# Epsilon as a third triple in the aggregation of LayerNorm's statistics

**Trace summary.** The page is one execution under the profiler, slowest core; times in us unless marked ns, Lnnn a source line. Parts: engine busy times, 40 slices in busy tenths (PEclk is TensorE's granted clock), DMA queues, the critical chain, the costliest instruction groups (busy, mean ns, idle before and its releaser), DMA issues.

```text
span 130.7 us, 3103 instructions; the slowest of 8 cores (129.4 to 130.7 us)
## 1 busy us (share of the span) xinstructions
PE 121.0 (93%) x1128; PEld 75.3 (58%) x1128; DVE 85.0 (65%) x285; ACT 60.8 (46%) x125; POOL 41.3 (32%) x93
## 2 busy tenths in 40 slices
PE   7959999999999998999989999999999979999990
PEld 2348443664354756654756554555355668988980
DVE  0643789977948662478577789678777734443573
ACT  3021230993062675535663338334457646558340
POOL 3541610789600242622000895014601112100000
PEclk9986999999999999999999999999999999999999
DMA  4999699930000000000000000000000000000001
GB/s 83 162 305 280 225 296 414 272 135 0 5 0 5 0 3 3 0 5 0 0 5 0 3 0 5 0 0 0 5 0 0 5 0 0 0 5 0 0 0 43
DMA packets 2928, 7.39 MB, mean 57 GB/s; under 512 B 916, under 2 KB 1889, under 8 KB 2530
## 3 DMA queue, kind: packets, MB, share of 16 engines
q1 hardware_dynamic: 2626, 6.74, 17.2%
q10 hardware_dynamic: 288, 0.46, 1.7%
HBM read 7.07 MB, written 0.13 MB: 55 GB/s over the span
## 4 chain that ended last, share of the span: by engine, by line
PE 68%; DVE 17%; issue 4%; ACT 4%; POOL 3%; DMA 2%; ACTq 0%; POOLq 0%
PE score L1208 14%; PE big L1017 6%; PE score L992 5%; PE misc L1049 5%; PE misc L930 3%; PE misc L957 3%; PE misc L1158 2%; PE misc L1071 2%; DMA xs<-in_x 2%; PE misc L965 2%; PE big L1115 2%; PE misc L940 2%; DVE mhl L789 2%; PE misc L1061 2%; PE big L1139 2%
## 5 line engine op out<-in xcount | busy, mean ns | idle before, releaser
L1208 PE MATMUL score<-oneb 128*128 128x512 bf16 x112 | 34.7, 409 | 1.1 <-POOL oneb L502 1.0
L438 POOL TENSOR_TENSOR rs<-rs,mhalf 128x1 f32<-128x1 f32 (+1 forms) x18 | 10.0, 553 | 52.8 <-DVE rs L740 52.8
L789 DVE TENSOR_REDUCE mhl<-score 128x4 bf16<-128x308 f32 (+1 forms) x40 | 21.6, 559 | 4.4 <-PE score L992 4.2
L586 ACT ACTIVATE P<-big 128x1024 f32<-128x1024 f32 (+1 forms) x16 | 15.9, 1016 | 15.2 <-PE big L1036 15.2
L1208 PEld LDWEIGHTS score<-oneb 128*128 128x128 bf16 x112 | 11.1, 106 | 10.7 <-issue 5.8
L545 ACT ACTIVATE hT<-misc,tab 128x128 f32<-128x128 f32 x16 | 7.2, 458 | 18.9 <-PE misc L940 14.3
L1049 PE MATMUL misc<-P,Vp 77*32 77x128 f32 (+1 forms) x320 | 12.5, 278 | 1.2 <-ACT P L586 0.6
L819 DVE TENSOR_TENSOR xs<-xs,misc 128x128 f32<-128x128 f32 x14 | 4.0, 286 | 10.5 <-PE misc L930 5.5
L1049 PEld LDWEIGHTS misc<-P,Vp 77*32 77x32 f32 (+1 forms) x320 | 7.7, 109 | 4.8 <-ACT P L586 3.6
L751 DVE TENSOR_SCALAR xn<-xs,mv,rs 128x128 f32<-128x128 f32 x16 | 7.0, 437 | 3.9 <-POOL rs L438 3.9
L476 POOL TENSOR_TENSOR GW<-W,G 128x128 f32<-128x128 f32 (+1 forms) x10 | 7.8, 781 | 0.3 <-DVE G L709 0.2
(11 more groups left out here) (178 smaller groups left out, 234.8 us busy)
## 6 DMA issues: line engine op xcount, KB each, us to landing
WS<-in_ws SPq DMA_DIRECT2D x1, 1536.0 KB, 11.8
W<-in_w SPq DMA_DIRECT2D x1, 1472.0 KB, 18.2
W<-in_w SPq DMA_DIRECT2D x1, 1152.0 KB, 14.5
W<-in_w SPq DMA_DIRECT2D x1, 768.0 KB, 12.6
W<-in_w ACTq DMA_DIRECT2D x1, 320.0 KB, 6.8
W<-in_w SPq DMA_DIRECT2D x1, 320.0 KB, 7.0
gb<-in_gb SPq DMA_DIRECT2D x1, 320.0 KB, 12.1
xb<-in_xb SPq DMA_DIRECT2D x1, 320.0 KB, 12.4
```

The source lines that it names most:

```text
L438: g.tensor_tensor(rs[0:t, o, s, 1:2], rs[0:t, o, s, 0:1], mhalf[0:t], ALU.pow).then_inc(rstd[s], 1)
L586: nc.scalar.activation(P[s][0:kw, 8 * half:8 * half + 8, :].rearrange("p (g h) q -> p g (h q)", g=4), big[0:kw, :, 2 * half * T:2 * (half ...
L789: v.tensor_reduce(mhl[:, s, 32 * g:32 * g + 4], at(item)[:, 0:4 * kw].rearrange("p (h k) -> p h k", h=4), AX, ALU.max).then_inc(free(item), 1)
L1208: mm(score[:, turn % NB, :].rearrange("p (h k) -> p h k", h=8), oneb[:], oneb[:, 0:64].unsqueeze(1).broadcast_to([128, 8, 64]), start=True ...
```

**Timings so far.**

| | before |
|---|---|
| median of 3 executions | 132.88 us (132.71 to 134.34) |
| profiled execution, its own time | 132.65 us |
| its span on the slowest core | 130.7 us (cores 129.4 to 130.7) |
| TensorE busy (fillers among it) | 121.0 us, 93% |
| VectorE busy | 85.0 us, 65%, 285 instructions |
| ScalarE / GpSimd busy | 60.8 us / 41.3 us |
| L740 addition of epsilon | 18 times, median 153 ns |
| L738 aggregation, 128 partitions | 16 times, mean 182 ns |
| L438 power on GpSimd | 18 times, mean 553 ns |

**Task.**

```python
def _ln(x, w):                       # EPS = 1e-5
    mu = jnp.mean(xf, axis=-1, keepdims=True)
    var = jnp.mean(jnp.square(xf - mu), axis=-1, keepdims=True)
    y = (xf - mu) * jax.lax.rsqrt(var + EPS)
    return y * w[None, None, :]
...
def layer_norm(x, gamma=None, beta=None):     # EPS = 1e-06
    mu = jnp.mean(x32, axis=-1, keepdims=True)
    var = jnp.var(x32, axis=-1, keepdims=True)
    y = (x32 - mu) * jax.lax.rsqrt(var + EPS)
```

**Patch.** Statistics leave two triples (count, mean, count times variance) for each row of 128 values. The tile that holds them gets room for a third: count 0, mean 0 and 128 times epsilon, filled once at the start by three memsets of VectorE. The aggregation reads nine values in place of six, and its variance then has epsilon in it. The addition of its own is gone with its semaphores, and GpSimd reads the variance from the aggregation's result. The tile has three rows: norms of `x` with 1e-5, the norm of the context, norms of `x` with 1e-6.

```diff
+def stats_row(k):
+    return 1 if k == 4 else 0 if LN_EPS[k] == 1e-5 else 2
...
-        bst, mv, rs = sb("bst", [128, 2, B, 6]), sb("mv", [128, 2, B, 2]), sb("rs", [128, 2, B, 2])
+        bst, mv, rs = sb("bst", [128, 3, B, 9]), sb("mv", [128, 2, B, 2]), sb("rs", [128, 2, B])
...
             def root(k, s):
-                o, eps, rstd = (1, lc_eps, lc_rstd) if k == 4 else (0, ln_eps, ln_rstd)
+                o, var, rstd = (1, lc_var, lc_rstd) if k == 4 else (0, ln_var, ln_rstd)
                 t = C if k == 4 else 128
-                pool.wait_ge(eps[s], LN_TURN[k])
-                g.tensor_tensor(rs[0:t, o, s, 1:2], rs[0:t, o, s, 0:1], mhalf[0:t], ALU.pow).then_inc(rstd[s], 1)
+                pool.wait_ge(var[s], LN_TURN[k])
+                g.tensor_tensor(rs[0:t, o, s:s + 1], mv[0:t, o, s, 1:2], mhalf[0:t], ALU.pow).then_inc(rstd[s], 1)
...
             v.memset(onesf[:], 1.0).then_inc(const_ready, 1)
+            v.memset(bst[:, :, :, 6:8], 0.0).then_inc(eps_ready, 1)
+            v.memset(bst[:, 0:2, :, 8:9], 128 * 1e-5).then_inc(eps_ready, 1)
+            v.memset(bst[:, 2, :, 8:9], 128 * 1e-6).then_inc(eps_ready, 1)
...
-                v.bn_stats(bst[0:t, o, s, :], src[0:t, s, :]).then_inc(bn[s], 1)
+                v.bn_stats(bst[0:t, e, s, 0:6], src[0:t, s, :]).then_inc(bn[s], 1)
                 dve.wait_ge(bn[s], n)
-                v.bn_aggr(mv[0:t, o, s, :], bst[0:t, o, s, :]).then_inc(var[s], 1)
-                dve.wait_ge(var[s], n)
-                v.tensor_scalar(rs[0:t, o, s, 0:1], mv[0:t, o, s, 1:2], LN_EPS[k], None, ALU.add).then_inc(eps[s], 1)
+                dve.wait_ge(eps_ready, 3)
+                v.bn_aggr(mv[0:t, o, s, :], bst[0:t, e, s, :]).then_inc(var[s], 1)
...
-                v.tensor_scalar(xn[:, s, :], src[:, s, :], mv[:, o, s, 0:1], rs[:, o, s, 1:2],
+                v.tensor_scalar(xn[:, s, :], src[:, s, :], mv[:, o, s, 0:1], rs[:, o, s:s + 1],
                                 ALU.subtract, ALU.mult).then_inc(done[s], 1)
```

More of the change, by code:

```diff
@@ L322, in build @@
         late_full, late_free = ([sem(f"{n}{i}") for i in range(4)] for n in ("late_full", "late_free"))
-        ln_bn, ln_var, ln_eps, ln_rstd, ln_xn = (sems(n) for n in ("ln_bn", "ln_var", "ln_eps", "ln_rstd", "ln_xn"))
-        lc_bn, lc_var, lc_eps, lc_rstd, lc_xn = (sems(n) for n in ("lc_bn", "lc_var", "lc_eps", "lc_rstd", "lc_xn"))
+        ln_bn, ln_var, ln_rstd, ln_xn = (sems(n) for n in ("ln_bn", "ln_var", "ln_rstd", "ln_xn"))
+        lc_bn, lc_var, lc_rstd, lc_xn = (sems(n) for n in ("lc_bn", "lc_var", "lc_rstd", "lc_xn"))
+        eps_ready = sem("eps_ready")
         rope_done, q_cast, qm_ready, k_ready, kb_ready, kx_ready = (sems(n) for n in (
@@ L725, in statistics @@
             def statistics(k, s):
-                o, bn, var, eps = (1, lc_bn, lc_var, lc_eps) if k == 4 else (0, ln_bn, ln_var, ln_eps)
+                o, bn, var = (1, lc_bn, lc_var) if k == 4 else (0, ln_bn, ln_var)
+                e = stats_row(k)
                 t, n = (C if k == 4 else 128), LN_TURN[k]
@@ L747, in normalize @@
                     v.scalar_tensor_tensor(out=ctxs[0:t, s, :], in0=src[0:t, s, :], scalar=mv[0:t, o, s, 0:1],
-                                           in1=rs[0:t, o, s, 1:2].broadcast_to([t, D]), op0=ALU.subtract,
+                                           in1=rs[0:t, o, s:s + 1].broadcast_to([t, D]), op0=ALU.subtract,
                                            op1=ALU.mult).then_inc(done[s], 1)
                     return
-                v.tensor_scalar(xn[:, s, :], src[:, s, :], mv[:, o, s, 0:1], rs[:, o, s, 1:2],
+                v.tensor_scalar(xn[:, s, :], src[:, s, :], mv[:, o, s, 0:1], rs[:, o, s:s + 1],
                                 ALU.subtract, ALU.mult).then_inc(done[s], 1)
```

**Estimate beforehand.** The prediction took the LayerNorms to be bound by latency, not by an engine's throughput. Five places times 0.17 us is 0.85 us, adjusted to 0.8 us: 132.1 us, range 131.3 to 133.0 us.

**After the run.** The edit saved 0.57% of the run time.

| | before | after |
|---|---|---|
| median of 22 executions | 132.72 us | 131.92 us |
| ratio after/before | | 0.9943 (95%: 0.9919 to 0.9967) |
| profiled execution, its span on the slowest core | 130.7 us | 129.7 us |
| VectorE busy, instructions | 85.0 us, 285 | 82.4 us, 270 |

The kernel is faster by 0.6%. Of 132.72 us the ratio is 0.76 us, with an interval of 0.44 to 1.08 us. This ratio and the later ones leave out executions in which some cores ran markedly slower at a lower granted clock, which the medians include. Eighteen additions are gone and three memsets have come.

The account below looks back on a forecast made before the run.

Parts of the forecast that it names:

- Price of one addition on the latency: Each norm on the path: GpSimd starts 0.19 us sooner, less about 0.02 us for the third triple, leaving 0.17 us.
- The sum: Whole kernel: five places on the chain that ended last, times 0.17 us, is 0.85 us, taken as 0.8 us.
- First missed step: The chain passes the statistics only at 3.95, 28.76, 67.55, 88.62 and 104.01 us; the other additions gain only idle time.
- Second missed step: Each of the five places on the chain that ended last gains the same 0.17 us.
- a parallel branch can become the last one: Behind each of the five places, another branch may end last; a little was taken off the gain.
- The other side: TensorE's fixed order turns shifted arrivals into new waits; aggregation 0.09 us longer in each of 18: 133.4 us.
- The three memsets: Fills of the constants before 3.95 us, while VectorE still waits for the input: no cost.

**Why the prediction was right, and where two of its steps missed.**

**The main cause.** The kernel is faster because an addition on VectorE is no longer in the way at eight of the 18 norms: both samples' first norm, both norms of the context, and one norm each near 28, 67, 88 and 104 us. With the addition put back at these eight alone, the kernel took 1.0001 times the time of before (0.9978 to 1.0024), and the stretch from the second norm to the end was 99.75 us against 99.79 before. With it put back at the other ten alone, the ratio was 0.9919 (0.9885 to 0.9954) and the stretch 99.30 us against 99.29 of the changed kernel. Which norm of the two first ones, and which of the context's, counts was not separated.

**Price of one addition on the latency: right.** The prediction took 0.17 us for each norm on the path: 0.19 us for the addition with its hand-over, less 0.02 us for the longer aggregation. From the aggregation's start to GpSimd's start it was 0.45 us and is 0.27, so 0.18 us. The third triple costs 14 ns (182 to 196 ns), and with the triple in and the addition kept the kernel took 1.0015 times the time of before (0.9985 to 1.0046). The Trainium skill, page "VectorE: DVE Perf Modes", section on the TRN2 errata, gives about 150 cycles at 0.96 GHz as the fixed term of a VectorE operation, an estimate of 0.156 us for one of a single value; the 0.154 us of the addition agree.

**The sum: right by luck, as two errors cancel.** Five places at 0.17 us were forecast, 0.85 us, taken as 0.8; the traces have 0.83 us and the timed ratio 0.76 us (0.44 to 1.08). But the terms are 0.18 at the first norm, 0.15 ahead of the second, and 0.20, 0.10, 0.11 and 0.09 us near 28, 67, 88 and 104 us. Three places gave 0.21 us less than forecast, and two norms that weren't counted gave 0.15 us.

**First missed step: five places, and "Elsewhere other work of TensorE stands between, and the gain there is idle time of an engine that isn't last."** The five places were read off a list of the chain's longest pieces. The whole chain before passes the statistics at eight: also at the two norms of the context (22.75 and 25.09 us) and at sample 1's second norm (34.38 us). The latter brought 0.02 us, the two of the context 0.15 us together. VectorE has other work behind them and was busy for 4.65 of the 5 us from 20 to 25 us on core 0 before. An addition for which nobody waits, put back behind each aggregation, loses exactly this gain (20.74 us for the stretch, 20.73 before, 20.58 after). So it is VectorE's occupation, not latency.

The 0.15 us isn't the price of two additions, but what was left until TensorE became the last. Before (core 1) and after (core 0), the last transposition of the attention and the residual addition ahead of the second norm:

```profile
26.16 0.31 DVE L812 STREAM_TRANSPOSE oT<-avm 128x128 f32<-128x128 f32 x1
27.05 0.29 DVE L819 TENSOR_TENSOR xs<-xs,misc 128x128 f32<-128x128 f32 x1 [0.58 <-PE misc L1061]
```

```profile
25.40 0.31 DVE L822 STREAM_TRANSPOSE oT<-avm 128x128 f32<-128x128 f32 x1
26.78 0.29 DVE L829 TENSOR_TENSOR xs<-xs,misc 128x128 f32<-128x128 f32 x1 [1.07 <-PE misc L1071]
```

From one to the other it was 0.89 us and is 1.38, on every core to within 0.01: VectorE is ready 0.64 us earlier in this stretch, and all but 0.15 us of it is spent waiting for TensorE. Part of the 0.64 us is one multiplication (`avm`) that took 0.60 us and now takes 0.23; no run shows why.

**Second missed step: 0.17 us at every place.** Near 67, 88 and 104 us it was 0.09 to 0.11, as another branch became the last one. Near 67 us the normalization waits for VectorE's own queue, and that in turn for TensorE. Core 4's timeline before, with the addition:

```profile
66.40 0.65 PE L1049 MATMUL misc<-P,Vp 77*32 77x128 f32 x16
66.60 0.18 DVE L738 BATCH_NORM_AGGREGATE mv<-bst 128x2 f32<-128x6 f32 x1
66.82 0.15 DVE L740 TENSOR_SCALAR rs<-mv 128x1 f32<-128x1 f32 x1
66.90 0.42 DVE L709 TENSOR_TENSOR G<-misc,gb 128x256 f32<-128x256 f32 x1
67.06 0.55 POOL L438 TENSOR_TENSOR rs<-rs,mhalf 128x1 f32<-128x1 f32 x1 [4.03 <-DVE rs L740]
67.24 0.30 DVE L801 STREAM_TRANSPOSE avt<-misc 128x128 f32<-128x128 f32 x1
...
67.96 0.34 DVE L751 TENSOR_SCALAR xn<-xs,mv,rs 128x128 f32<-128x128 f32 x1
```

and core 4 of the changed kernel:

```profile
65.82 0.64 PE L1059 MATMUL misc<-P,Vp 77*32 77x128 f32 x16
66.01 0.20 DVE L750 BATCH_NORM_AGGREGATE mv<-bst 128x2 f32<-128x9 f32 x1
66.12 0.39 DVE L719 TENSOR_TENSOR G<-misc,gb 128x256 f32<-128x256 f32 x1
66.29 0.55 POOL L445 TENSOR_TENSOR rs<-mv,mhalf 128x1 f32<-128x1 f32 x1 [3.84 <-DVE mv L750]
66.53 0.32 DVE L811 STREAM_TRANSPOSE avt<-misc 128x128 f32<-128x128 f32 x1
...
67.26 0.34 DVE L761 TENSOR_SCALAR xn<-xs,mv,rs 128x128 f32<-128x128 f32 x1
```

The power is done at 67.61 before, 0.35 us ahead of the normalization, so its latency is free here. From the aggregation's start to the normalization's start it is 1.36 us and then 1.25, so 0.11 us. VectorE's queue gained the full price: `G` starts 0.30 us after the aggregation before and 0.11 after. But the transposition behind it (`avt`) reads what TensorE's matmuls on `P` and `Vp` wrote. Before, it starts 0.19 us after their end (66.40 + 0.65 to 67.24), held by the queue; after, 0.07 us behind it (65.82 + 0.64 to 66.53), and 0.05 to 0.07 us is what it takes at the six places of core 4 where VectorE sits idle for such a matmul. So 0.07 us of the gain ends in waiting for TensorE, on all eight cores alike. This is read from the traces; no run isolates it. With the addition that nobody waits for, this stretch is back at 17.33 us (17.32 before, 17.22 after), so what the addition cost here is shown to be VectorE's occupation.

Near 88 us the norm itself gains its 0.17 us, and a second branch takes part of it. Core 4 before:

```profile
87.67 0.18 DVE L738 BATCH_NORM_AGGREGATE mv<-bst 128x2 f32<-128x6 f32 x1
...
88.71 0.35 DVE L751 TENSOR_SCALAR xn<-xs,mv,rs 128x128 f32<-128x128 f32 x1
...
88.99 0.49 ACT L535 ACTIVATE FW<-misc 128x384 f32<-128x384 f32 x1 [1.38 <-PE misc L1194]
...
89.48 0.46 ACT L545 ACTIVATE hT<-misc,tab 128x128 f32<-128x128 f32 x1
...
90.08 0.46 PE L959 MATMUL misc<-hT,W 128*128 128x128 f32 x2
```

and after:

```profile
86.98 0.20 DVE L750 BATCH_NORM_AGGREGATE mv<-bst 128x2 f32<-128x9 f32 x1
...
87.85 0.35 DVE L761 TENSOR_SCALAR xn<-xs,mv,rs 128x128 f32<-128x128 f32 x1
...
88.30 0.49 ACT L542 ACTIVATE FW<-misc 128x384 f32<-128x384 f32 x1 [1.37 <-PE misc L1204]
...
88.68 0.45 ACT L552 ACTIVATE hT<-misc,tab 128x128 f32<-128x128 f32 x1
...
89.28 0.46 PE L969 MATMUL misc<-hT,W 128*128 128x128 f32 x2
```

The aggregation and ScalarE's copy `FW`, which doesn't depend on the norm, both lie 0.69 us earlier than before. The normalization lies 0.86 earlier, but `hT`, which reads the transposed norm, stands behind `FW` on ScalarE and lies only 0.80 earlier, as does the projection. So 0.11 of 0.17 us gets through. Near 104 us the same holds with another partner: on core 4 the transpose of the norm moved by 0.98 us and TensorE's next item, which needs the MLP's hidden values from ScalarE, by 0.90, where the residual addition ahead of the norm had moved by 0.81. Then 0.09 us gets through: that item's weights are loaded 0.22 us behind the end of ScalarE's `hid`, as where TensorE sits idle for `hid` near 52 us, and before it was 0.31 us. That ScalarE is what holds both back is read from the rows and wasn't isolated by a run. The prediction knew of this ("a parallel branch can become the last one") but took only a little off for it; it was 0.06 to 0.08 us at each of three places.

**The other side: not seen.** The forecast's way to a slower kernel was that TensorE's fixed order turns shifted arrivals into new waits, beside a longer aggregation. TensorE's order took back part of the gain, as told above, but no stretch after the second norm got longer than before, and the aggregation grew by 14 ns, not by 90. (The 133.4 us given for this case had no sum behind it.) The three memsets cost nothing: they start by 0.97 us on core 4, and VectorE then sits idle for 2.58 us until the input has landed.

**What to carry to other kernels.**

Ask of each operation on a small statistic whether something waits for its result or whether its engine is full at that spot, and how closely behind it the next branch ends. Here it was worth 0.18 us where the chain was alone, about 0.1 us where another engine's work ended just behind, and next to nothing at ten of 18 places; with an addition left on the engine but out of the chain, 0.48 of the 0.83 us stayed. Don't count the places in a list of the chain's longest pieces: short instructions drop out of it, and two of the norms that mattered had. And when the effect is smaller than the spread of whole executions, cut the traces at instructions that every core has: the stretches agreed within about a tenth at most, mostly within 0.02 us, where the timed ratio was uncertain by a third of a microsecond.

**What was unexpected of the hardware.**

VectorE starts an instruction that waits for nothing while the one ahead is still listed as running. The independent `G` began 0.11 us after the start of a 0.20 us aggregation, while in the kernel before the addition that depends on the aggregation (0.18 us there) began 0.22 us after its start, 0.04 us after its end. The Trainium skill, page "VectorE: DVE Perf Modes", section "The DRAIN you can't avoid", says that a next operation that is not held starts earlier than the pipeline's flush; the trace agrees. So this dependent pair has about twice the spacing of the independent one, and folding the second into the first saves the wait along with the work.

Three more values in an aggregation cost 14 ns, about 5 ns each.
